# Regrouping TensorE's queue in the last attention group: three scores, both halves of the values, one score

## The chip, the cores and the metric

The kernel runs on one NeuronCore of a Trainium2 chip. The metric is the device time of one execution in microseconds (us); less is better. Before the change the median of three runs is 753.57 us (753.41 to 753.89).

## What is computed

The reference, cut to what matters here: a cross attention with a residual, then a feed-forward network of one expert with a residual. There are 2048 tokens, 1601 keys, 256 channels and 16 heads of 16 channels.

```python
q, k, v = layernorm(x) @ wq + bq, ctx @ wk + bk, ctx @ wv + bv      # 2048 / 1601 / 1601 rows of 256
score = einsum('bhqd,bhkd->bhqk', q, k) / sqrt(16)                  # 16 heads
x = x + einsum('bhqk,bhkd->bhqd', softmax(score), v) @ wo + bo
y = layernorm(x)
top1 = argmax(y.mean(axis=1) @ Wr + br)                             # one expert for the sequence
x = x + relu(y @ W1[top1] + b1[top1]) @ W2[top1] + b2[top1]
```

## The kernel before

**Tiles and loops.** The tokens are cut into four chunks of 512 (NC = 4, QC = 512), the heads into four groups of four (NG = 4, HG = 4), the keys into 13 tiles of 128, the last with 65 (KT = 13). A unit is one chunk with one group of heads, so there are 16 units, and `group(unit)` (line 1297) writes TensorE's instructions for each. A unit has 13 tiles of keys, and for each tile four scores (one for each head) and one product with the values in two parts.

**A score** (`scores`, line 1218; the matmul has line 1232) multiplies one tile of keys with the 512 queries of one head and writes one PSUM bank. Three banks carry scores (NE = 3), in turn. The score with number e therefore waits at line 1229 until the exponential with number e-3 has been taken out of the same bank.

**ScalarE** takes the scores in order: line 806 reads the bank, computes exp and writes `probs` in `r_p` (the name in the profile). Four of the tiles' `probs` are kept (PR = 4). At the third tile of a unit (LAG = 2) ScalarE first copies the finished values of the unit before out of PSUM (`take_att`, line 788).

**The values** (`times_v`, line 1235; line 1252 is the matmul) multiply the four heads' `probs` of one tile with the values, side by side in four groups of 32 columns, into one bank, V_BANK. Part 0 is the first 256 queries, part 1 the other 256. For the first tile of a unit part 0 does all 512 queries, part 1 does nothing, and part 0 waits for `take_att` of the unit before.

**The order** of these on TensorE is a string, one letter for each step: s is a score, v a half of the values, m a step of the maximum pass (line 1214), which exists for all units ahead of the last. The scores run two tiles (LEAD = 8 scores) ahead of the values. The first 15 units follow ORDER, the last one follows LATE_ORDER (line 108), which has no m: 11 times the same six letters for the 44 scores that are left, then four v.

**The close steps.** In the last unit, `group` puts close steps behind halves of the values (lines 1309 to 1312): twelve projections of the first three chunks (line 1289) and then two turns, transposes of the normalised rows of the first chunk (line 1148). `closed(half)` (line 1293) says how many have been issued up to a half, by the number of the half: 14 steps over 22 halves. VectorE takes each projection (lines 1080 to 1083), and after the two turns it copies them (line 1041), takes their statistics (line 1024) and low parts (line 1031), does the same for the second chunk, and then inverts the turned denominators of the last chunk (line 1057).

**Behind the last values** ScalarE copies them (line 788), SyncE and ScalarE's queue move them (lines 534, 540 and 812), TensorE transposes the denominators (line 1374), ScalarE computes a root (line 793) and spreads the inverted denominators (line 821). Then come the projections of the last chunk, the choice of the expert, the load of its weights, and the feed-forward network. `keep_clock` (line 1361) issues matmuls without a use where TensorE would idle there.

The few lines that set the order:

```python
ORDER = ("mmvsssmvvmssmvssmvssmvssmsmvssmvssmsm"                     # first of its three lines
LATE_ORDER = "ssvssv" * (KT - LAG) + "vv" * LAG                      # line 108
if e >= NE: pe.wait_ge(prob_s, e - NE + 1)                           # in scores, line 1229
return min(EARLY, EARLY * half // (2 * (KT - LAG)))                  # in closed; EARLY is 14
```

Of the kernel before, what the change touches and what calls it, by code (L numbers as in the profile page):

```python
# [5 lines left out]
def cross_attention_then_expert_ffn(  # L6
# [58 lines left out]
    KT = -(-KEYS // P)  # L65
# [27 lines left out]
    LAG = 2  # L93
# [11 lines left out]
    ORDER = ("mmvsssmvvmssmvssmvssmvssmsmvssmvssmsm"  # L105
             "vssmsvmssmvssmsvmssvmsmssvvmsssvvmmss"
             "mvsmssvmssmvsmssvmssmvssmvssmsmvssmvv")
    LATE_ORDER = "ssvssv" * (KT - LAG) + "vv" * LAG
    assert [ORDER.count(x) for x in "smv"] == [KT * HG, GP * TQ * NQ + 1, 2 * KT]

    BEGIN = ["ctx_t 0", "ctx_t 1", "k 0", "ctx_t 2", "x_t 0", "ctx_t 3", "k 1", "q 0", "k 2", "k 3"]
# [14 lines left out]
    with ctx:  # L126
# [1017 lines left out]
        def _(pe):  # L1144
# [152 lines left out]
            def group(unit):  # L1297

                count = dict(s=LEAD + unit * KT * HG, m=NFIRST + unit * IN_GROUP, v=unit * 2 * KT)
                for what in ORDER if unit < LAST_GROUP else LATE_ORDER:  # L1300
                    n = count[what]
# [182 lines left out]
```

## Time and profile before

| | before |
|---|---|
| median of three runs | 753.57 us |
| the profiled execution's own time | 753.35 us |
| its span in the profile | 751.6 us |
| TensorE (PE) busy | 737.2 us, 98% |
| VectorE (DVE) busy | 593.2 us, 79% |
| ScalarE (ACT) busy | 534.9 us, 71% |
| GpSimd (POOL) busy | 83.5 us, 11% |
| share of the chain that ended last on PE | 94% |

Times in the profile count from the start of the span. PE is TensorE's matmuls, PEld its weight loads, which overlap them; DVE is VectorE, ACT ScalarE. The last group, to which the change applies, runs from about 595 to 634 us. A matmul's end is modelled, so starts are safer to read than durations; the chain's pieces are counted from one step's end to the next and add up without gaps. In the timeline, merged lines give the start of the first instruction and the time to the end of the last.

### The profile page before, as it was taken

What the parts mean: (1) busy time and instruction counts of PE and PEld (TensorE: products, weight loads), DVE (VectorE), ACT (ScalarE), POOL (GpSimd) and SP (SyncE); (2) the same over time, 40 slices, a digit from 0 to 9 for tenths busy, and PEclk for the clock granted to TensorE, in tenths of its full rate; (3) what the DMA queues carried; (4) which work ended last, traced back from release to release, by engine and by line L of the source; (5) the groups of instructions that cost most, each with busy time, mean ns of one, the idle gap of its engine ahead of it and who ended that gap; (6) DMA issues with size and microseconds to landing.
All of it is one profiled execution on the core that took longest, in us unless ns stands there. A gap on an engine that the chain in (4) does not pass through costs nothing.

```text
span 751.6 us, 14876 instructions
## 1 busy us (share of the span) xinstructions
PE 737.2 (98%) x6074; PEld 395.7 (53%) x6074; DVE 593.2 (79%) x801; ACT 534.9 (71%) x997; POOL 83.5 (11%) x111
## 2 busy tenths in 40 slices
PE   5999999999999999999999999999999999999998
PEld 4754444444444444444444444445444445779988
DVE  2758889999999999999999999999998047754341
ACT  3612278888888888889888888988888865383450
POOL 5421214100000021000002100000210000062000
PEclk9999999999999999999999999999999999999999
DMA  9888780000101010010102001010100000020011
GB/s 235 217 164 225 199 298 10 23 24 8 31 2 32 9 53 24 8 30 3 32 5 56 24 8 31 2 31 3 39 3 8 10 2 9 19 101 1 29 36 50
DMA packets 23908, 39.31 MB, mean 52 GB/s; under 512 B 4731, under 2 KB 13764, under 8 KB 23840
## 3 DMA queue, kind: packets, MB, share of 16 engines
q1 hardware_dynamic: 21022, 33.97, 17.1%
q0 software_dynamic: 1792, 4.18, 1.9%
q8 instruction: 48, 0.79, 0.4%
q10 hardware_dynamic: 1026, 0.21, 0.2%
q14 instruction: 20, 0.16, 0.1%
HBM read 22.27 MB, written 13.50 MB: 48 GB/s over the span
## 4 chain that ended last, share of the span: by engine, by line
PE 94%; DVE 3%; DMA 2%; ACT 1%; issue 0%; SPq 0%; ACTq 0%
PE ps L1252 29%; PE ps L1232 23%; PE ps L1214 17%; PE ps L1324 3%; PE ps L1189 2%; PE ps L1289 2%; PE ps L1443 2%; PE ps L1442 2%; PE ps L1441 2%; PE ps L1421 2%; PE ps L1422 2%; PE ps L1426 2%; PE ps L1172 2%; PE ps L1178 1%; PE ps L1148 1%; DVE part_max L953 1%
## 5 line engine op out<-in xcount | busy, mean ns | idle before, releaser
L953 DVE TENSOR_REDUCE part_max<-ps 128x2 f32<-128x804 f32 x512 | 483.1, 991 | 38.2 <-PE ps L1214 30.7
L806 ACT ACTIVATE r_p<-ps 128x512 f32<-128x512 f32 (+1 forms) x832 | 441.6, 596 | 82.7 <-PE ps L1232 64.4
L1252 PE MATMUL ps<-r_p,v_all 128*32 128x256 f32 (+2 forms) x3200 | 252.5, 398 | 0.8 <-ACT r_c L788 0.3
L1232 PE MATMUL ps<-r_kq 50*128 50x512 f32 (+1 forms) x832 | 228.5, 457 | 0.0
L1214 PE MATMUL ps<-r_kq 48*128 48x402 f32 x1024 | 217.9, 397 | 0.8 <-DVE part_max L953 0.8
L1232 PEld LDWEIGHTS ps<-r_kq 50*128 50x128 f32 (+1 forms) x832 | 107.1, 180 | 116.9 <-ACT r_p L806 89.8
L1214 PEld LDWEIGHTS ps<-r_kq 48*128 48x128 f32 x1024 | 99.5, 184 | 81.8 <-issue 45.1
L1252 PEld LDWEIGHTS ps<-r_p,v_all 128*32 128x32 f32 (+1 forms) x3200 | 67.9, 108 | 102.2 <-issue 66.8
L1116 DVE TENSOR_TENSOR hid<-r_c,hid 128x512 fp32r<-128x512 f32 x32 | 24.7, 780 | 35.9 <-ACT hid L852 35.7
L865 ACT ACTIVATE r_c<-ps,b_sb 128x512 f32<-128x512 f32 x32 | 21.9, 687 | 27.2 <-PE ps L1426 24.6
L1443 PE MATMUL ps<-w_high,hid 128*128 128x256 f32 x128 | 36.0, 281 | 0.0
L1442 PE MATMUL ps<-w_low,hid 128*128 128x256 f32 x128 | 36.0, 281 | 0.0
L1441 PE MATMUL ps<-w_high,hid 128*128 128x256 f32 x128 | 36.0, 281 | 0.0
L769 ACT ACTIVATE r_p<-ps,bq_sb 128x512 f32<-128x512 f32 x8 | 5.5, 687 | 39.7 <-PE ps L1189 39.7
L698 POOL DMA_DIRECT2D den_flat<-denominators x3 | 1.8, 589 | 264.8 <-DMA r_c<-r_c 264.8
L720 POOL TENSOR_TENSOR xs<-xs,b_row 128x256 f32<-128x256 f32 x16 | 17.0, 1103 | 108.6 <-DMA b_row<-in_L_ffn_b 108.6
L1080 DVE TENSOR_TENSOR xs<-ps,xs 128x256 f32<-128x256 f32 x16 | 6.8, 424 | 27.9 <-PE ps L1289 27.8
L1324 PE MATMUL ps<-k_part 128*128 128x512 f32 x84 | 27.7, 432 | 0.0
L1421 PE MATMUL ps<-x_high,w_high 128*128 128x512 f32 x64 | 25.4, 397 | 1.0 <-ACT w_high L843 1.0
L1422 PE MATMUL ps<-x_low,w_high 128*128 128x512 f32 x64 | 25.3, 396 | 0.0
L1442 PEld LDWEIGHTS ps<-w_low,hid 128*128 128x128 f32 x128 | 24.1, 188 | 0.1
L1441 PEld LDWEIGHTS ps<-w_high,hid 128*128 128x128 f32 x128 | 24.1, 188 | 0.1
(123 smaller groups left out, 464.3 us busy)
## 6 DMA issues: line engine op xcount, KB each, us to landing
r_kq<-q_terms SPq DMA_DIRECT2D x32, 192.0 KB, 3.6
r_kq<-k_terms SPq DMA_DIRECT2D x8, 600.4 KB
q_terms<-q_part SPq DMA_DIRECT2D x8, 512.0 KB, 4.5
k_terms<-k_part SPq DMA_DIRECT2D x4, 800.5 KB, 11.0
xs<-in_x SPq DMA_DIRECT2D x4, 512.0 KB, 13.1
q_terms<-q_part SPq DMA_DIRECT2D x8, 256.0 KB, 4.6
xs<-in_x POOLq DMA_DIRECT2D x1, 2048.0 KB, 12.1
out_x<-xs SPq DMA_DIRECT2D x16, 128.0 KB, 1.8
```

The costliest lines, as they stand in the source:

```text
L806: act.activation(probs[0:rows, s % PR, j, :], ps[0:rows, e % NE, :], ACT.Exp, scale=SCALE).then_inc(prob_s, 1)
L953: dve.reduce_max(part_max[:, unit % 2, :, j, t, quarter], ps[:, bank:bank + 2, 0:MW], AX.X).then_inc(max_s, 1)
L1116: dve.tensor_tensor(hid[:, 1, c % 2, f, :], hid_raw[:, i % 4, :], hid[:, 0, c % 2, f, :].bitcast(fp32), ALU.subtract).then_inc(hid_low_s, 1)
L1214: last = pe.matmul(ps[:, bank + a, 0:MW], qbuf[half, g * GP + j, t * P:(t + 1) * P], kpack[half, g * GP + j, o:o + MW], start=True, stop=True)
L1232: pe.matmul(ps[0:rows, e % NE, :], kpack[half, pair, kt * P:kt * P + rows], qbuf[half, pair, :], start=True, stop=True).then_inc(score_s, 1)
L1252: last = pe.matmul(ps[j * COL:(j + 1) * COL, V_BANK, cols], v, probs[0:rows, s % PR, j, cols], start=(kt == 0), stop=(kt == KT - 1 and par ...
L1324: pe.matmul(ps[:, V_BANK, :], k_part[:, 0, 0, 0:P], k_part[:, 0, 0, 0:QC], start=True, stop=True)
L1421: pe.matmul(ps[:, i % 4, :], w1_high[:, b, rows], x_high[:, b, cols], start=(b == 0), stop=False)
L1422: pe.matmul(ps[:, i % 4, :], w1_high[:, b, rows], x_low[:, c, b, :], start=False, stop=False)
L1441: pe.matmul(y, h, w2_high[:, f, :], start=(f == 0), stop=False)
L1442: pe.matmul(y, h, w2_low[:, f, :], start=False, stop=False)
L1443: last = pe.matmul(y, l, w2_high[:, f, :], start=False, stop=(f == FT - 1))
```

## The change

It changes the string that orders TensorE's steps in the last unit. Each of its 11 repeats had two scores, a half of the values, two scores, a half; it now has three scores, both halves, one score. The four v at the end stay.

```diff
@@ -105,7 +105,7 @@
     ORDER = ("mmvsssmvvmssmvssmvssmvssmsmvssmvssmsm"
              "vssmsvmssmvssmsvmssvmsmssvvmsssvvmmss"
              "mvsmssvmssmvsmssvmssmvssmvssmsmvssmvv")
-    LATE_ORDER = "ssvssv" * (KT - LAG) + "vv" * LAG
+    LATE_ORDER = "sssvvs" * (KT - LAG) + "vv" * LAG
     assert [ORDER.count(x) for x in "smv"] == [KT * HG, GP * TQ * NQ + 1, 2 * KT]
```

## Rows read from the trace of the kernel before

**Rows 1.** The page: busy time, share of the span and instructions by engine.

```profile
PE 737.2 (98%) x6074; PEld 395.7 (53%) x6074; DVE 593.2 (79%) x801; ACT 534.9 (71%) x997; POOL 83.5 (11%) x111
```

**Rows 2.** Table by stage; busy time by engine, granted clock, DMA share, GB/s.

```profile
core 0: us, PE busy (x) PEld busy (x) DVE busy (x) ACT busy (x) POOL busy (x), PEclk, DMA share, GB/s
0.00:20.00 20.00, 12.14 (x47) 8.48 (x48) 6.20 (x19) 6.85 (x14) 10.99 (x20) 1.00 0.95 241
...
595.70:632.40 36.70, 36.66 (x266) 17.28 (x266) 17.74 (x58) 23.20 (x44) 0.00 (x0) 1.00 0.02 5
```

**Rows 3.** Chain of waits, last group: start, length, engine and line, instructions.

```profile
595.13 0.57 ACT r_c L788
...
595.74 1.06 PE ps L1252 x8
...
597.24 1.06 PE ps L1289 x4
598.30 0.43 PE ps L1232 x2
598.73 0.57 PE ps L1252 x8
599.30 0.67 PE ps L1232 x2
599.97 0.57 PE ps L1252 x8
...
631.90 0.60 PE ps L1148 x4
...
632.52 0.70 DVE x_high L1041
```

**Rows 4.** Last group: a row of the waits (us, times, longest); exponentials' group.

```profile
PEld ps L1232 <- ACT r_p L806: 2.7, 7, 0.8
...
L806 ACT ACTIVATE r_p<-ps 128x512 f32<-128x512 f32 x39 | 20.8, 597 | 12.0 <-PE ps L1232 12.0
```

**Rows 5.** Timeline around two stalled scores: start, length, engine, line.

```profile
598.23 0.50 PE L1232 MATMUL ps<-r_kq 50*128 50x512 f32 x2
...
598.82 0.60 ACT L806 ACTIVATE r_p<-ps 128x512 f32<-128x512 f32 x1 [0.47 <-PE ps L1232]
...
599.47 0.18 PEld L1232 LDWEIGHTS ps<-r_kq 50*128 50x128 f32 x1
...
599.89 0.42 PE L1252 MATMUL ps<-r_p,v_all 128*32 128x256 f32 x4
...
603.58 0.51 PE L1232 MATMUL ps<-r_kq 50*128 50x512 f32 x2
...
604.12 0.60 ACT L806 ACTIVATE r_p<-ps 128x512 f32<-128x512 f32 x1 [0.92 <-PE ps L1232]
...
604.59 0.37 PEld L1232 LDWEIGHTS ps<-r_kq 50*128 50x128 f32 x2 [0.41 <-issue]
...
605.20 0.42 PE L1252 MATMUL ps<-r_p,v_all 128*32 128x256 f32 x4
```

**Rows 6.** Chain of waits in the group before: both halves together, three scores together.

```profile
581.83 1.00 PE ps L1252 x16
582.83 0.66 PE ps L1232 x3
```

**Rows 7.** Timeline behind the last group.

```profile
634.42 0.60 ACT L788 ACTIVATE r_c<-ps 128x512 f32<-128x512 f32 x1 [1.98 <-PE ps L1252]
...
637.16 0.42 PE L1374 MATMUL ps<-ident,xn_t 16*128 16x16 f32 x4
...
638.00 0.28 ACT L793 ACTIVATE sd<-mv,eps_sb 128x4 f32<-128x4 f32 x1
...
638.17 0.54 DVE L1057 RECIPROCAL rec_t<-ps 128x64 f32<-128x64 f32 x1
```

## The prediction

> **What bounds the kernel now.** I read the busy shares first, then the chain of waits through the last group, then a table by stage, and last single instructions around one stalled score. TensorE is busy 98% of the span [rows 1], so an order of its instructions can matter; whether it does is decided in the last group, from 595.7 to 632.4 us, the only place where LATE_ORDER is used. There TensorE is busy for all of the stretch at full granted clock (the 2.4 GHz level), ScalarE for 23.2 of 36.7 us and VectorE for 17.7 [rows 2]. The chain of waits runs through TensorE alone from 595.74 to 632.50 and then passes to VectorE, which takes the second turn of the first chunk [rows 3]. So every 0.1 us by which that turn ends later should be on the end of the kernel.
>
> I call the work on one tile of keys a slot: four scores, two halves of the values, and one or two close steps. Read the chain's pieces as prices. Two scores cost 0.43 us, a half of the values 0.57, a projection 1.06 [rows 3]. One pair of scores costs 0.67 instead of 0.43: it is stalled. The table of waits says on whom: seven weight loads of scores wait for the exponentials on ScalarE [rows 4]. ScalarE itself is idle for 12.0 us of this stretch, waiting for scores [rows 4]. Both wait for each other because only three PSUM banks carry scores: score e waits at line 1229 until the exponential of score e-3 has emptied its bank.
>
> **How long a bank takes to come round.** [rows 5] show it twice. A pair of scores starts at 598.23; the exponential of its first score starts at 598.82 and takes 0.60, to 599.42; the weights of the fourth score load at 599.47; the values behind it start at 599.89. That is 1.66 us from the start of a score to the start of what follows the score three later. The other instance: 603.58, exponential at 604.12, the pair at 604.59 whose two loads end at 604.96, values at 605.20: 1.62 us. I take 1.64.
>
> **The change, part by part.** It adds and removes no instruction and no DMA; it regroups 11 slots of TensorE's queue. Old: two scores, half, two scores, half. New: three scores, half, half, one score. Since the next slot begins with three, from the second slot on four scores stand in a row, a, b, c, d, and d needs the bank of a. Free of waits, four scores take 0.86 us (twice 0.43 [rows 3]; three in a row cost 0.66 where nothing waits [rows 6]); here a to the values behind d takes 1.64. The stall of 0.78 us is in front of both halves and the closes, because TensorE works through its queue in order; behind those wait ScalarE (next score), VectorE (the closes) and, at the end, the turn.
>
> Removed: (1) the old stalls: with 0.67 in place of 0.43 where they are largest; all of them together are at most the 2.7 us of [rows 4]. (2) Where no close separates the halves, they stand together: two halves in a row cost 1.00 us [rows 6] against twice 0.57, so 0.14 less.
>
> Which halves are followed by a close comes from closed(): 14 closes over 22 halves, by the half's number and not by the scores, so this stays. Of the ten slots after the first, three have one close after the second half (the two halves together), four have one after the first half (half, close, half), two have two, and the last has the two turns.
>
> Sum of the new order, in the chain's times:
> - First slot. The third score now stands ahead of the first values. Its bank comes free when the last exponential ahead of the copy of the old values ends, at 595.13 where that copy begins [rows 3]; by the same 0.05 and 0.42 as above the values could start at 595.60, but they wait for the copy until 595.74 [rows 3] anyway. Cost nothing; what covers it is that copy. Values to 596.80, first projection to 597.86 (0.44 earlier than now), and the fourth score, which is a of the next slot, starts at 597.86.
> - Ten times 1.64 from a to the values: 16.4.
> - Behind it, three slots of 1.00 + 1.06 = 2.06, four of 0.57 + 1.06 + 0.57 = 2.20, two of 3.26, and the last of 0.57 + 0.60 + 0.57 + 0.60 = 2.34 (a turn is the piece of 0.60 in [rows 3]): 6.18 + 8.80 + 6.52 + 2.34 = 23.8.
> - The second turn ends at 597.86 + 16.4 + 23.8 = 638.1, against 632.50 now: **5.6 us later**.
>
> Not shown by the trace: four scores in a row with nothing between. Upper bound: the round trip as read, perhaps with the 1.66 each time (+0.2), and 0.14 more where a close stands between two halves instead of beside scores (six slots, +0.8). Lower bound: if the weights of the values behind d load ahead while d waits, the 0.42 from d to the values shrinks to a score's 0.21, ten times 0.21 = 2.1 less, and with 1.62 each time 0.2 less again. I take the rows as they stand, since the same wait on the same line gave 1.62 and 1.66 with the values directly behind it.
>
> **What is late next.** After the turn VectorE works without a gap to 638.17, when it takes the turned denominators [rows 7]. The other branch there is: last values, copy at 634.42, transposes at 637.16, 0.42 long, so ready some 0.6 us before VectorE is. In the new order the very last score and its exponential stand behind the second turn: 0.2 us on that branch, 0.3 if the values wait for the exponential (a score's start plus 1.2 against 0.21 + 1.00). ScalarE's root at 638.00, 0.28 long, would end at 638.5, ahead of the 638.71 at which VectorE wants it [rows 7]. All hidden, with 0.2 to 0.3 us to spare; without that cover at most 0.3 is added. Exponentials are never late for values: two slots lie between them.
>
> The profiled execution took 753.35 us, 1.75 beside its span of 751.6, and is 0.22 under the median of 753.57. Forecast: 753.57 + 5.6 = **759.2 us**.
>
> **Rivals.**
> - *The stall is halved by weights loaded ahead* (the lower bound taken in full): 5.6 - 2.3 = 3.3 us over before, 756.9. For it: weight loads do overlap matmuls. Against it: both stalled rows show 0.42 behind the fourth score's load. Chance 7%.
> - *The grouping wins.* If a bank were back within the 0.64 us that lie between a and d, nothing stalls: the ten slots cost 8.6 + 23.8, the turn ends at 630.3, 2.2 us earlier: 751.4. For it: the old stalls vanish and halves merge. Against it: the exponential alone takes 0.60 [rows 5], before the 0.54 to 0.59 ahead of it. It decides from a round trip (a's start to d's load) below about 0.85: then the ten stalls of at most 0.21 no longer outweigh the 2.2. Chance 4%. The Trainium skill (TensorEngine Tiling, Key Properties) says that changing the tiling mode drains TensorE, which favours fewer switches between scores and values; the trace agrees with 1.00 against 1.14 for two halves. By that rule alone the change would be faster.
> - *The clock falls.* TensorE would idle some 0.8 us in every 3.7 to 4.9. If the granted clock went to 1.2 GHz, each slot's 3 us of work would double: 3 us more for one slot (762), some 30 for all (789). Against it: in the first 20 us TensorE is busy only 12.14 us and the granted clock is 1.00 [rows 2]. Chance 3%. The Trainium skill (TensorE: Matmul & The Clock Gate, A second HAM failure mode: psum-queue depth-cycling) warns of this pattern, short idles from cycling through banks that make the clock swing between its levels; the row of the first 20 us does not bear it out.
> - *No difference*: the new stalls just balance the saved ones (a stall near 0.22 in place of 0.78). Nothing in the rows has that size. Chance 2%.
>
> **How the numbers follow.** The forecast has 84%. Its bounds run from the halved stall, 756.9, to 1.3 over (0.2 + 0.8 + 0.3), 760.5; the runs shown spread by up to 0.3 around their median, so the range is 756.8 to 760.8. It leaves out the clock and the cases without a loss, and whatever moves a term by more than the rows allow. A measurement of this kernel can tell about 0.2%, 1.5 us. Faster 4%, same 2%, slower 94%: the forecast, the halved stall and the clock are all slower by more than that.
>
> **What would show it.** In the profile after: pieces of four scores in the chain of about 1.6 us, ten of them, and the wait of score weights for exponentials up from 2.7 us to nearly 10; halves together at 1.00; ScalarE idle more, not less; the second turn ending near 638.1 and all behind it shifted by the same amount. Wrong would be: four scores in 0.9 us, a branch of denominators that ends later than VectorE, or a granted clock under 1.00.

## The result and the profile after

The changed kernel takes 758.89 us (median of six runs, 757.92 to 760.43), the kernel before on the same chip 753.49. The ratio is 1.0069, 95% interval 1.0048 to 1.0091: slower by 5.4 us where 5.6 were forecast.

The profiled execution of the changed kernel has a span of 758.0 us, 6.4 more than before. Not all of that is the change. The chain of waits at the start of both kernels, with start and length of each piece, differs before any changed instruction runs. After:

```profile
4.84 12.41 DMA r_p<-in_ctx
...
41.36 5.59 PE ps L1324 x24
```

and before:

```profile
1.86 7.89 DMA r_p<-in_ctx
...
40.16 5.59 PE ps L1324 x24
```

The first loads landed later in this execution, and the last group starts 1.06 us later than in [rows 3]. So lengths are compared from here on, not times of day.

First the page's busy times, then the stage of the last group in the table by stage (busy time by engine, granted clock, DMA share, GB/s), both of the changed kernel:

```profile
PE 737.6 (97%) x6074; PEld 395.8 (52%) x6074; DVE 593.7 (78%) x801; ACT 534.5 (71%) x997; POOL 83.4 (11%) x111
```

```profile
595.70:638.00 42.30, 37.70 (x271) 17.19 (x263) 17.37 (x58) 23.14 (x45) 0.00 (x0) 1.00 0.02 4
```

TensorE's busy time in the whole kernel is what it was [rows 1]. In the last group it now idles for 4.6 us, where it idled for nothing before [rows 2], and the granted clock is still 1.00. The chain of waits through that group:

```profile
596.19 0.57 ACT r_c L788
596.75 0.04 issue
596.80 1.06 PE ps L1252 x8
597.86 1.06 PE ps L1289 x4
598.92 0.48 PE ps L1232
599.40 0.59 ACT r_p L806
600.00 0.04 issue
600.04 0.50 PE ps L1232
600.54 1.00 PE ps L1252 x16
601.54 1.06 PE ps L1289 x4
...
604.77 1.06 PE ps L1289 x4
605.84 0.57 PE ps L1252 x8
...
638.20 0.60 PE ps L1148 x4
638.80 0.02 issue
638.82 0.70 DVE x_high L1041
```

In [rows 3] this chain was TensorE alone. Now it leaves TensorE once in every slot: a score (0.48), its exponential on ScalarE (0.59), the fourth score (0.50), then the values. That is 1.62 us for a row of four, and the ten rows are 1.55 to 1.62, 16.05 together. The halves together take 1.00, a close between two halves 1.06 and the half behind it 0.57, as anywhere else. From the first values to the end of the second turn it is 42.00 us here and 36.76 before: 5.24 us more. The waits of this stretch (us in total, times, longest) say who waited:

```profile
ACT r_p L806 <- PE ps L1232: 18.6, 10, 2.8
PEld ps L1232 <- ACT r_p L806: 9.4, 11, 0.9
...
PE ps L1232 <- ACT r_p L806: 4.5, 10, 0.5
```

The score weights' wait of [rows 4] grew from 2.7 to 9.4 us, and TensorE's matmuls waited ten times for an exponential, 4.5 us in all. ScalarE's wait for scores grew as well, to 18.6 us (before, the same view gives 13.5 for 595 to 632 us; the 12.0 of [rows 4] is counted to 628 us): each waits for the other. Neither of the two rows of TensorE measures a stall, though: in the run e10_before_four_banks below no pair in the chain is stalled, and the weights' row, over 595 to 632 us, is larger than the 2.7 of the kernel before:

```profile
PEld ps L1243 <- ACT r_p L813: 3.9, 10, 0.8
```

And the kernel before, with pairs at 0.67, has no row of matmuls that waited for an exponential. The lengths in the chain are the measure.

Behind the group of the changed kernel, in the timeline:

```profile
641.09 0.60 ACT L788 ACTIVATE r_c<-ps 128x512 f32<-128x512 f32 x1 [1.30 <-PE ps L1252]
...
643.83 0.42 PE L1374 MATMUL ps<-ident,xn_t 16*128 16x16 f32 x4
...
644.48 0.54 DVE L1057 RECIPROCAL rec_t<-ps 128x64 f32<-128x64 f32 x1
...
644.66 0.28 ACT L793 ACTIVATE sd<-mv,eps_sb 128x4 f32<-128x4 f32 x1
```

The copy stands 2.29 us behind the turn's end at 638.80, against 1.92 before (634.42 less 632.50), so this branch lost 0.37 of its slack. The reciprocal still starts when VectorE has finished, 5.7 us behind the turn as in [rows 7]: the 0.37 cost nothing. The cover was thin, though: ScalarE's root ends at 644.94, 0.08 before the reciprocal does (645.02), where the prediction reckoned with 0.2 to spare.

### The profile page after: what moved, and what is told of

Read it like the earlier page. It is cut to its first block, busy times and chain, and to the rows that moved or that the text cites. A ratio compares the mean times of both kernels' runs of the same rounds, so it can differ in the third digit from the quotient of the medians.

```text
span 758.0 us, 14876 instructions
## 1 busy us (share of the span) xinstructions
PE 737.6 (97%) x6074; PEld 395.8 (52%) x6074; DVE 593.7 (78%) x801; ACT 534.5 (71%) x997; POOL 83.4 (11%) x111
## 4 chain that ended last, share of the span: by engine, by line
PE 92%; DVE 3%; DMA 2%; ACT 2%; SPq 1%; issue 0%; ACTq 0%
PE ps L1252 29%; PE ps L1232 22%; PE ps L1214 17%; PE ps L1324 3%; PE ps L1289 2%; PE ps L1189 2%; PE ps L1442 2%; PE ps L1443 2%; PE ps L1441 2%; PE ps L1421 2%; PE ps L1422 2%; PE ps L1426 2%; DMA r_p<-in_ctx 2%; PE ps L1178 1%; PE ps L1172 1%; DVE part_max L953 1%
```

## Experiments

The theory to test, the bank theory: four scores in a row over three banks, and TensorE's queue stops at the fourth until the first one's exponential is out. Its rivals: the lump theory (ScalarE is starved because both halves and the closes stand together) and the switch theory (changes between scores, values and closes cost the time). All times are compared with runs of the kernel before on the same chip; "of before" is that ratio with its 95% interval. The medians of the kernel before lie between 753.33 and 753.49 us on all of them, so runs are set beside each other too.

**e1_four_banks**, the changed order with one more bank for scores, the closes on three banks until the turns:

```diff
+    def score_bank(e):
+        return e % NE if e < FOUR_FROM else (2, 0, 1, 7)[(e - FOUR_FROM) % 4]
...
+        def close_bank(k):
+            return M_BANK + (k % 3 if k < EARLY else k % 4)
...
-                if e >= NE:
+                if e == FOUR_FROM + 3:
+                    pe.wait_ge(max_s, NITEMS)
+                elif e >= FOUR_FROM + 4:
+                    pe.wait_ge(prob_s, e - 4 + 1)
+                elif e >= NE:
```

> The changed order, with a fourth PSUM bank for the scores of the last group, so that a score waits for the one four before it. Bank theory (four scores in a row over three banks, and the queue stops at the fourth until the first one's exponential is out): the ten stalls of 0.75 us go, the halves stay together, the second turn ends 2.2 us earlier than in the kernel before (which takes 753.5): about 751.3 us. Lump theory (ScalarE is starved because both halves and the closes stand together, wherever banks are): the lumps are the same, so most of the loss stays, 757 to 759. Switch theory (what costs are the changes between scores, values and closes): same sequence of kinds, so 758.9.

Measured: 749.03 us, 0.994 of before (0.9927 to 0.9954), 4.3 us faster than the kernel before. The stalls go, and the lump and switch theories fall as causes of the loss: both forecast that it stays. But it is 2.3 us better than the bank theory gave. Its chain of waits shows why:

```profile
599.31 1.06 PE ps L1302 x4
600.37 0.67 PE ps L1243 x4
601.04 0.57 PE ps L1263 x8
```

Four scores without a wait take 0.67 us, not twice 0.43. The prediction's price was wrong by 0.2 for each of ten rows.

**e2_filled**, three banks, the closes between the third and the fourth score (the steps that put closes behind halves of the values are taken out, and c is a close in the string):

```diff
-    LATE_ORDER = "sssvvs" * (KT - LAG) + "vv" * LAG
+    CLOSES_IN = [1, 1, 1, 2, 1, 1, 1, 2, 1, 1, 2]
+    LATE_ORDER = "".join("ss" + "c" * n + "svvs" for n in CLOSES_IN) + "vv" * LAG
...
+                    elif what == "c":
+                        close(n)
```

> The changed order on three banks, but the closes stand between the third and the fourth score of a row instead of behind the halves. Bank theory: a close of 1.06 us between the third and the fourth score covers the 0.75 us stall, all halves stand together at 1.00, and the first projection fills the wait for the copy of the old values: the last values end 3.0 us earlier than before, the branch of the denominators decides, 0.6 us of slack goes, 753.5 - 3.5 = about 750.0 us. Lump theory: scores come in lumps of three or four against 1.00 us of values now, so less starved than with 2.06 us: some gain, 755 to 757. Switch theory: one more change of kind in a row for each close, none fewer: 759 or more.

Measured: 752.09 us, 0.9981 (0.9972 to 0.999). Faster than before, so a close does cover the stall, but by 1.3 us instead of 3.5. The chain of waits:

```profile
603.97 0.66 PE ps L1233 x3
604.63 1.93 PE ps L1290 x8
606.55 0.43 PE ps L1233
606.98 1.00 PE ps L1253 x16
```

Three scores cost 0.66 and the single one 0.43, 1.09 together where 0.86 was reckoned. One score costs what two cost.

**e3_five_three**, rows of five and three scores in turn:

```diff
-    LATE_ORDER = "sssvvs" * (KT - LAG) + "vv" * LAG
+    LATE_ORDER = "sssvv" + "sssssvvsssvv" * ((KT - LAG) // 2) + "s" + "vv" * LAG
```

> The changed order with rows of five and three scores in turn instead of four and four; both halves together as in the changed kernel. Bank theory: a row of three does not stall, a row of five stalls once for the fourth (0.6) and again for the fifth (0.49 behind it), 1.06 us for two slots against 1.5 with rows of four: five times 0.45 less, about 2 us faster than the changed kernel, 756.7 us. Lump theory: the lumps are larger and more uneven, so slower than the changed kernel, over 759. Switch theory: as many changes, 758.9.

Measured: 756.58 us, 1.0045 (1.0031 to 1.0058). Faster than the changed kernel although its lumps are larger, as only the bank theory has it. A row of five in the chain of waits, from its first score to the values 2.10 us (1.64 and another 0.49 would be 2.13):

```profile
604.20 0.47 PE ps L1232 x2
604.67 0.59 ACT r_p L806
605.26 0.04 issue
605.31 0.99 PE ps L1232 x2
606.29 0.57 PE ps L1252 x8
```

**e4_three_in_row**, never more than three scores in a row, halves apart:

```diff
-    LATE_ORDER = "sssvvs" * (KT - LAG) + "vv" * LAG
+    LATE_ORDER = "sssvsv" * (KT - LAG) + "vv" * LAG
```

> Three scores, a half, one score, a half: never more than three scores in a row, halves apart. Bank theory: from a score to the one three later there are at least 1.21 us of work, as long as a bank takes (1.2), so almost no stall, not even the old ones; halves cost 0.57 each: the turn ends 1.0 to 1.6 us earlier than before, 751.9 to 752.5 us. Lump theory: three scores and one score are more uneven than two and two, so slower than before, between 754 and 756. Switch theory: as many changes as before, 753.5.

Measured: 754.18 us, 1.0 (0.9985 to 1.0016), so a miss of 1.7 us. Its chain has no exponential in the ten slots, as forecast, but the lone score costs 0.43 here too: 0.66 + 0.43 for four, where the kernel before pays 0.86 and its stalls. Ten times 0.23 for the single scores is more than the 1.3 us or so that the old stalls were worth (e10 below): from the first values to the end of the second turn this run takes 37.58 us, the kernel before 36.76.

So a second theory was needed, for what scores cost: two scores in different halves of TensorE's rows run side by side (the heads of a pair lie on rows 0 and up and 64 and up, line 1230). The next two runs with another order of heads test it.

**e5_same_half**, e1 with another order of heads in the last unit, for scores and exponentials alike; the diff is against e1:

```diff
+    def head_at(unit, j):
+        return (2, 1, 3, 0)[j] if unit == NC * NG - 1 else j
...
-                pair, a = divmod(g * HG + j, 2)
+                pair, a = divmod(g * HG + head_at(unit, j), 2)
```

> Run e1_four_banks (749.0 us) with the four heads of a slot of the last unit in the order 2, 1, 3, 0, for scores and exponentials alike, so that a row of four scores uses the halves of TensorE's rows as upper, upper, lower, lower in place of lower, upper, lower, upper. Pair theory (two scores next to each other in different halves run side by side, so that four free scores cost 0.67 us and not the 0.86 of the prediction): only the middle two pair, the row costs three times in place of two, 0.22 us more in each of ten slots: 749.0 + 2.2 = about 751.2 us. Theory that four in a row cost 0.67 because only changes between scores and values cost time: no difference, 749.0.

Measured: 749.38 us, 0.9949 (0.9936 to 0.9962), as e1. The pair theory in this form falls: upper, upper, lower, lower costs 0.67 as well. Either halves do not matter, or a half's scores can pass those of the other half. Run e9 tells these apart.

**e6_half_exp**, the changed kernel with shorter exponentials. From the third tile of the last unit on, the exponentials of the second 256 queries are left out:

```diff
-                    act.activation(probs[0:rows, s % PR, j, :], ps[0:rows, e % NE, :], ACT.Exp,
+                    w = QC // 2 if s >= (NC * NG - 1) * KT + LAG else QC
+                    act.activation(probs[0:rows, s % PR, j, 0:w], ps[0:rows, e % NE, 0:w], ACT.Exp,
```

> The changed kernel on its three banks; the exponentials of the last unit from the third tile of keys on take only 256 of 512 queries (the other half of these probabilities is left as it was). Bank theory: the exponential lies in the round trip of a bank, so every one of the ten rows gets shorter by what it gets shorter; from the pace of exponentials in the traces (0.48 us for 512 columns) I estimate 0.24 us less: 758.9 - 2.4 = about 756.5 us. Lump theory or switch theory: ScalarE has idle time anyway and the order of kinds is the same, so 758.9.

Measured: 756.47 us, 1.0046 (1.0031 to 1.006), 2.4 under the changed kernel. Even in the changed kernel ScalarE idles for nearly half of this stretch, and yet TensorE gains what one exponential gets shorter, 0.21 us, ten times: in the chain, from the first values to the end of the second turn, 2.13 us of the 2.4. In the chain of waits the piece of 0.59 is 0.38, and its neighbours stay:

```profile
599.01 0.48 PE ps L1233
599.49 0.38 ACT r_p L807
599.87 0.04 issue
599.91 0.50 PE ps L1233
```

**e7_filled_pairs**, e2 with two scores on either side of the closes; the diff is against e2:

```diff
-    LATE_ORDER = "".join("ss" + "c" * n + "svvs" for n in CLOSES_IN) + "vv" * LAG
+    LATE_ORDER = "".join("ss" + "c" * n + "ssvv" for n in CLOSES_IN) + "vv" * LAG
```

> Run e2_filled with the scores as two, closes, two in place of three, closes, one, still on three banks. Pair theory: two scores cost 0.43 us on either side of the closes, 0.86 together, in place of 0.66 + 0.43 = 1.09 measured in e2: 0.23 us less in each of ten slots, 2.3 us under e2 (0.9981 of before, 751.9): about 749.6 us. The bank theory adds no stall, since a close and two scores (1.49 us) stand between a score and the one three later. Without pairs: as e2, 751.9.

Measured: 750.61 us, 0.9963 (0.9949 to 0.9977); 749.6 was forecast, which is 0.9949, at the edge of the interval. In the chain the pairs cost 0.42 to 0.43, beside the turns 0.37:

```profile
607.35 0.43 PE ps L1233 x2
607.78 1.06 PE ps L1290 x4
```

**e8_four_banks_ordered**, e1's four banks, and a slot as four scores, closes, both halves; the diff is the order's, against e2:

```diff
-    LATE_ORDER = "".join("ss" + "c" * n + "svvs" for n in CLOSES_IN) + "vv" * LAG
+    LATE_ORDER = "".join("ssss" + "c" * n + "vv" for n in CLOSES_IN) + "vv" * LAG
```

> Four banks as in e1, and the order of a slot is four scores, the closes, both halves. Bank and pair theory: no stall, 0.66 + 1.06 + 1.00 us for a slot with one close, no close between halves, the first projection fills the wait for the copy of the old values. Last values end at about 628.5 where the kernel before has 634.3 and e1 about 630.3; the branch of the denominators decides, which has 0.3 us of slack in e1: 1.6 us under e1, about 747.4 us, 0.992 of before. If the end of e1 is set by something else, it stays at 749.0.

Measured: 747.01 us, 0.9929 (0.9908 to 0.995), the fastest of all and 6.5 us under the kernel before. A slot and the end of the group in its chain of waits:

```profile
600.11 0.67 PE ps L1244 x4
600.78 1.06 PE ps L1303 x4
601.84 1.00 PE ps L1264 x16
...
624.26 1.02 PE ps L1156 x8
625.28 2.73 PE ps L1264 x48
628.01 1.02 PE ps L1156 x8
629.03 1.87 PE ps L1373 x8
630.90 0.35 PE ps L1386 x4
```

The chain no longer passes through VectorE's copy of the turns: the last values decide, as forecast, and end at 628.0. From there to the transposes of the denominators (L1386) it is TensorE's own queue, the second chunk's turns (1.02) and eight matmuls of `keep_clock` (1.87, L1373), and no wait for the moved denominators. Whether fewer of those eight would end sooner no run shows.

**e9_same_half_pairs**, e7 with the two scores of each pair in the same half of the rows (`head_at` as in e5, with the order 0, 2, 1, 3):

> Run e7_filled_pairs (750.6 us, 0.9963 of before) with the four heads of a slot of the last unit in the order 0, 2, 1, 3, for scores and exponentials alike, so that the two scores on either side of the closes use the same half of TensorE's rows (upper with upper, lower with lower). Run e5 showed no loss with upper, upper, lower, lower in one row of four. Theory of two streams (a half of the rows works on its own, the other half's scores pass it wherever they stand in the row; two scores of one half follow each other): a pair costs 0.65 in place of 0.43 us, 0.44 more in each of ten slots, some more in the first and in the scores made ahead: 4.4 to 5 us over e7, about 755 to 755.8. Theory that any two scores overlap, whatever half they use (a fixed 0.2 us for each change of kind and the like): no difference to e7, 750.6.

Measured: 754.06 us, 1.0011 (1.0002 to 1.002). A pair of one half costs 0.66 us:

```profile
605.40 0.66 PE ps L1237 x2
606.06 1.92 PE ps L1294 x8
```

From the end of the first values to the start of the last six halves it is 34.36 us against 29.78 in e7, 4.6 more, as the theory of two streams has it; the medians are 3.5 apart, less than the 4.4 forecast, with intervals that together leave about 1.2 us open. Two scores overlap only in different halves. With e5 this says that within a row the scores of one half are not held up by those of the other that wait ahead of them; that is worked out from the lengths of rows, no record shows one score passing another.

**e10_before_four_banks**, the kernel before with e1's banks:

> The kernel before (two, half, two, half) with the fourth PSUM bank of e1. Bank theory: its old stalls go, the excess of the pairs over 0.43 us in its chain of waits, 1.3 us in all, and nothing else: about 752.1 us, 0.998 of before. So of the 4.3 us that e1 is under the kernel before, about 3 belong to the grouping, once it has banks. If the fourth bank or the closes on three banks bring time by themselves, it gets near e1's 749.0.

Measured: 752.06 us, 0.9981 (0.9972 to 0.999). Its pairs are at 0.42 to 0.44 (0.37 beside the turns), also the one that was 0.67 in [rows 3]:

```profile
598.38 0.43 PE ps L1243 x2
...
599.38 0.42 PE ps L1243
```

So the bank alone is worth 1.3 us, and the remaining 3.0 us between this and e1 are what the grouping brings when nothing stalls. In the chains, from the first values to the end of the second turn, it is 2.69 us: 2.2 in the scores (rows of four at 0.67 in place of twice 0.43), the rest in halves that stand together.

**e11_rotated**, the changed kernel with two scores, both halves, two scores:

```diff
-    LATE_ORDER = "sssvvs" * (KT - LAG) + "vv" * LAG
+    LATE_ORDER = "ssvvss" * (KT - LAG) + "vv" * LAG
```

> The changed kernel with two scores, both halves, two scores in place of three, both halves, one: from the second slot on the same row of four scores over three banks and the same pairs of halves. Bank theory: the row decides and not where a slot begins, so as the changed kernel: 758.9 us, 0.3 more or less (the last two scores now stand behind the second turn). Theory that the uneven three and one cost the time and two and two would not: 753.5.

Measured: 758.9 us, 1.0072 (1.0058 to 1.0086), the changed kernel's time. Where a slot is said to begin does not matter; the four scores in a row do.

## Why the prediction was right, and where it was not

**The bound.** TensorE's queue in the last group, then VectorE, was the path that set the end, and 5.24 us more on it came out as 5.4 between the medians.

**The bank's round trip.** Read as 1.64 us from the first of four scores to the values, measured 1.60 on average. Ten times that is 0.35 less than reckoned and the only term of the sum that was off (from the first values to the end of the second turn 42.32 reckoned, 42.00 measured). It rests on three runs: with the bank there is no stall (e1), with a shorter exponential it shrinks by as much (e6), and in rows of five the second stall follows the first as reckoned (e3).

**Removed stalls and joined halves.** The halves came out at 1.00, and the old stalls were worth 1.3 us (e10), inside the 2.7 allowed. But the row that gave the 2.7 does not bound them: over the same stretch it is 3.9 in e10, which has no stall. The sum did not rest on it.

**What was added for safety and was not there.** The 0.14 for a close between two halves: it is 1.06 and 0.57 there too. And the 0.3 of the other branch: its 0.37, more than the 0.2 to 0.3 reckoned, stayed under VectorE's work.

**The step that failed** is "free of waits, four scores take 0.86 us (twice 0.43)". They take 0.67 (e1). So the stall of 0.78 was in truth 1.60 - 0.67 = 0.93. About 0.45 of that is TensorE's idle time (4.5 us in ten waits); the rest is that the fourth score then runs alone, 0.44 to 0.50 in the chain, where in a free row it adds next to nothing to the 0.66 of three. The forecast did not suffer, because it used the whole 1.64 and not a sum of scores and stall. But the rival in which the grouping wins was priced with it, at 751.4; with its condition met by a fourth bank it gives 749.03. The forecasts of e2 and e4 failed by the same step. The row of three at 0.66 [rows 6] was there to see: 0.43 for two and 0.66 for three should have led to the question what a single one and four cost. The Trainium skill (TensorEngine Tiling (Array Packing), Key Properties) says that different tiles can load weights and multiply in parallel. The runs agree where tiles differ (0.43 for a pair in two halves) and show the other case (0.66 for a pair in one half, e9).

**The rivals.** No weights loaded ahead brought the stall down by half: behind the fourth score the values still start some 0.43 later. The clock did not fall, with TensorE busy 37.70 of 42.30 us and ten idle times: the granted clock stayed 1.00.

## What to carry to other kernels

With n result banks, count how many producers stand in a row in an in-order queue: from a producer to the one n later there must be as much other work as a bank takes to come round, here 1.2 us over three banks; a consumer that is idle nearly half the time does not help, since it is latency and not rate that is missing (e6). Put other work into that gap (e7, no bank more) or add a bank (e1, e8); with the fourth bank the same regrouping that cost 5.4 us is worth 3 (e1 against e10). Read a stall from the lengths in the chain, not from the waits of the weight loads. And take the price of a row of short matmuls from rows of that same length and the same halves of the array, not from multiples of a shorter one.

## What the runs showed of the hardware

A score of 50 rows costs 0.43 us between other work; so do two in different halves of the rows, while two in the same half cost 0.66. Three and four in a row that uses both halves cost 0.66 to 0.67, also in the order upper, upper, lower, lower (e5). The exponential of the same 128 partitions took 0.59 us in the chain for 512 columns and 0.38 for 256, so half the columns saved 0.21 and not half.
